# Where GpSimd clears the key buffers and adds the output bias in the prologue of an attention

**Profile.** How to read it: one execution, slowest core, us unless ns; L and a number is a source line. 1 busy time by engine, 2 the same in 40 slices (tenths; PEclk the granted TensorE clock), 3 DMA queues, 4 the chain that set the end, 5 groups by cost and what they waited for, 6 DMA issues and landing times. The chain is left out here.

```text
span 1338.6 us, 23715 instructions
## 1 busy us (share of the span) xinstructions
PE 1074.4 (80%) x9343; PEld 887.3 (66%) x9344; DVE 825.8 (62%) x1468; ACT 648.3 (48%) x1094; POOL 382.1 (29%) x319
## 2 busy tenths in 40 slices
PE   6969996997965778756999577775689957599996
PEld 5658886997962466645898247664579857366664
DVE  6786645657468559955554855995555475344443
ACT  6555514425323447862563244787265345333332
POOL 1000002013033339940000332995000030144442
PEclk9989997998987888997899788899889955699999
DMA  8040002000000000002000000000100098534431
GB/s 272 1 133 1 1 0 98 2 1 1 1 1 0 0 21 27 23 2 67 0 1 1 1 0 17 28 26 2 63 6 1 1 335 288 171 110 123 123 125 34
DMA packets 45659, 70.50 MB, mean 53 GB/s; under 512 B 5666, under 2 KB 37171, under 8 KB 45301
## 3 DMA queue, kind: packets, MB, share of 16 engines
q1 hardware_dynamic: 39224, 45.39, 10.1%
q0 software_dynamic: 4992, 19.54, 4.7%
q10 hardware_dynamic: 1344, 4.19, 0.8%
HBM read 48.10 MB, written 17.73 MB: 49 GB/s over the span
## 5 line engine op out<-in xcount | busy, mean ns | idle before, releaser
L1151 ACT COPY at_area<-at_work 128x512 f32<-128x512 f32 (+1 forms) x136 | 91.1, 708 | 94.8 <-PE at_work L1259 40.2
L52 DVE TENSOR_TENSOR ml_rT<-ml_r_in,ml_rT 128x512 fp32r<-128x512 f32 x64 | 44.2, 690 | 89.7 <-ACT ml_r_in L1573 89.5
L1572 ACT ACTIVATE ml_rT<-ml_f,cols 128x512 fp32r<-128x512 f32 x64 | 44.3, 692 | 85.2 <-PE ml_f L47 85.2
L2183 PEld LDWEIGHTS moe_dn<-moe_w,moe_aT 128*128 128x128 f32 x312 | 59.3, 190 | 25.1 <-issue 19.1
L2164 PE MATMUL moe_up<-moe_w,moe_hsT 128*128 x156 | 74.7, 602 | 0.4 <-issue 0.4
L2183 PE MATMUL moe_dn<-moe_w,moe_aT 128*128 x312 | 73.8, 380 | 0.8 <-ACT moe_aT L2206 0.8
L1299 PE MATMUL at_work<-at_Kbd,at_area 32*32 32x128 f32 x2048 | 49.7, 303 | 29.4 <-DVE at_T L1436 27.1
L1259 PE MATMUL at_work<-w_qk,at_area 128*128 128x512 f32 x128 | 64.6, 663 | 9.6 <-ACT at_area L1147 9.6
L45 PE MATMUL ml_f<-ml_w,ml_rT 128*128 128x256 f32 x256 | 71.8, 281 | 0.0
L46 PE MATMUL ml_f<-ml_w,ml_rT 128*128 128x256 f32 x256 | 71.2, 278 | 0.0
L47 PE MATMUL ml_f<-ml_w,ml_rT 128*128 128x256 f32 x256 | 71.1, 278 | 0.0
(11 more groups left out here) (321 smaller groups left out, 3347.5 us busy)
## 6 DMA issues: line engine op xcount, KB each, us to landing
moe_w<-in_moe_w SPq DMA_DIRECT2D x16, 512.0 KB, 10.6
row_dram<-X SPq DMA_DIRECT2D x16, 512.0 KB, 5.1
at_Kbd<-at_area SPq DMA_DIRECT2D x128, 32.0 KB, 1.8
ml_w_in<-in_w SPq DMA_DIRECT2D x4, 1024.0 KB, 6.3
row_dram<-moe_hrow SPq DMA_DIRECT2D x8, 512.0 KB, 7.7
X<-in_x SPq DMA_DIRECT2D x6, 512.0 KB, 9.6
rows<-mod_rows_dram SPq DMA_DIRECT2D x1, 3072.0 KB, 11.4
w_ffn<-in_w_ffn SPq DMA_DIRECT2D x1, 2048.0 KB, 15.8
```

What stands on the lines that cost most here:

```text
L1151: return act.copy(out, in_)
L1572: act.activation(rT[:, n % RING, 0, :], f1[:, n % 2, :], ACT.Relu, bias=c.cols[:, col:col + 1])
L2183: last = pe.matmul(dn[:, j % 2, 0:DM], aT[:, j % 2, m, :], w2[:, bass.ds(e, 1), m, :], start=(m == 0), stop=(m == HM // P - 1))
```

**Starting point.**

| quantity | value |
|---|---|
| time, median of 3 runs | 1339.77 us (1339.1 to 1345.51) |
| profiled execution: its own time | 1340.57 us |
| profiled execution: span | 1338.6 us |
| granted TensorE clock, mean over the span | 0.897 |
| busy PE / DVE / ACT / POOL | 80% / 62% / 48% / 29% |
| prologue of the first half, first statistics to first transposes of L1267 | about 400 to 461 us |
| turning the third batch, L1252 at 432.87 us | 1.04 us |
| wait of PE for the last copy before L1267 | 1.10 us |
| VectorE idle before L1416, first and second half | 14.44, 14.67 us |
| first DMA of keys into Kbd, first half | 469.9 us |
| second half: four L1409, first and last batch | 2.92, 7.45 us |
| second half: idle of PE before the last batch | 5.28 us |
| granted clock from 461.3 to 490 us | 0.99 |
| score matmuls (L1299) of the two loops | four slices of 33.5 us each, between 487.1 and 907.5 us |

**Reference program.**

```python
# layer 1; sa, ca, ga come from a small modulation matrix
h = _layernorm(x, axis=-1) * (1 + ca) + sa           # this is H1 in the kernel
x = x + ga * _L1_attn_ref(h, ...)

# _L1_attn_ref
skip = x
h = _layernorm(x, ln1_g, ln1_b)                      # xhat, then gain and offset
src2 = _diff_attn(h, Wq, Wk, Wv, lq1, lq2, lk1, lk2, Wo, bo)
conn = skip + src2                                   # H1 + bo + out @ Wo.T
...
# _diff_attn
q = (x @ Wq.T)... * scale; k = (x @ Wk.T)...; v = (x @ Wv.T)...
att = softmax(nan_to_num(einsum('bnqd,bnkd->bnqk', q, k)))   # over 32 heads of one token
...
return out @ Wo.T + bo
```

**Modification.** The clear of `top` and of `Kbd` on GpSimd, so far behind the second reciprocal root, moves behind the eighth. Ahead of it GpSimd now waits for `xhat_ready` of the fourth batch, and the four bias additions follow with no wait of their own.

```diff
             for n in range(8):
                 rstd(n)
-                if n == 1:
-                    order.did(pool.memset(top[:], FMAX))
-                    pool.memset(Kbd[:], 0.0).then_inc(blank, 1)
-
+
+
+            pool.wait_ge(xhat_ready, h * B + B)
+            order.did(pool.memset(top[:], FMAX))
+            pool.memset(Kbd[:], 0.0).then_inc(blank, 1)
             for b in range(B):
                 part = c.H1[:, b * TJ:(b + 1) * TJ, :]
-                pool.wait_ge(xhat_ready, h * B + b + 1)
                 pool.tensor_tensor(part, part, c.bo1[:].unsqueeze(1).broadcast_to([P, TJ, DM]),
                                    ALU.add).then_inc(bias_added, 1)
```

**Effect.** Change in run time: -1.6%.

| | before | after |
|---|---|---|
| time, median | 1339.43 us (1337.76 to 1345.51, 4 runs) | 1321.86 us (1317.15 to 1324.58, 4 runs) |
| ratio after : before | | 0.9844, 95% interval 0.9819 to 0.987 |
| profiled execution, span | 1338.6 us | 1320.5 us |
| granted TensorE clock, mean | 0.897 | 0.906 |
| busy DVE | 825.8 us | 811.0 us |

The kernel is 1.6% faster. The number of instructions is the same (23,715) and GpSimd is as busy as before, but VectorE's busy time is 14.8 us lower, although its work is the same.

What follows compares the result with a forecast made beforehand. VectorE was taken to pace both prologues, with TensorE the limit after the change. Per half, 7.06 us sooner plus 2.46 us of clock make 9.5 us; 1339.8 - 19 = 1320.8 us, predicted as 1321 us, between 1316 and 1328 us.

Steps and rivals of the forecast that it cites:

- VectorE saves 7.62 us a half: Prologue of each attention half: normalising saves 1.54 us ahead of the first batch and 6.08 us in the last.
- TensorE becomes the limit and starts its last batch 7.06 us sooner: Prologue, last batch: TensorE loses its 5.52 us wait for the batch and is itself 1.54 us early.
- The clock gives 2.46 us a half back: Prologue, last batch: without the gap that lowered TensorE's clock it takes 10.80 us, not 13.26 us.
- The later end of clear and additions is harmless: After the fourth batch: clear ends near 442.4 us, keys first spread at 469.9 us; additions read only at attention's end.
- All of it reaches the end: From prologues to kernel end: TensorE and ScalarE carry the chain on, so the full 19 us arrives.
- A worse rhythm or a lower clock in the loops behind would cost about 27 us: Attention loops: clock a tenth lower in both, ending near 1348 us; chance of a slower kernel 0.02.

**Why the prediction was right.**

The main cause of the gain is that VectorE no longer has to wait for GpSimd. Beside the bias additions the four normalising instructions of the last batch took 7.46 us, and beside the clear those of the first took 2.92 us; now both take 1.38 us. Moving the additions alone gave 14.3 us in the two prologues (1323.11 us), moving the clear alone 4.6 us (1339.09 us), and both together 18.6 us (1321.86 us, ratio 0.9844, 0.9819 to 0.987).

Point by point:

- **VectorE saves 7.62 us a half.** It did, 1.54 us in the first batch and 6.08 us in the last. That VectorE is held back whole instruction by instruction, and not merely slowed, was not in the prediction. It was shown with the additions left in place but cut into quarters: each 0.40 us instruction then took 0.81 us and not 2.44 us, and the kernel took 1328.35 us.
- **TensorE becomes the limit and starts its last batch 7.06 us sooner.** Counted from the first reciprocal root it started 6.69 and 6.76 us sooner (45.67 to 38.98 us, 45.68 to 38.92 us). This term was slightly too large. In the second half it was so from the start, as the pause there was 5.28 and not 5.52 us, which makes 6.82 us. The prediction moved TensorE's earlier batches by 1.54 us as they stood, but the first batch spent longer at the low clock: its 16 matmuls took 9.03 and 8.98 us, before 8.52 and 8.74 us.
- **The clock gives 2.46 us a half back.** It gave 2.43 and 2.68 us (13.26 to 10.83 us, 13.48 to 10.80 us). With TensorE's pause filled by idle transposes and nothing else changed, the matmuls of that batch took 7.13 and not 9.32 us, and the kernel took 1336.4 us against 1342.23 us. So it is the pause that slows them and not GpSimd, whose additions ran at the same place.
- **The later end of clear and additions is harmless.** It is: they end at 454.8 us, VectorE is idle until 456.52 us, and the keys are first spread at 463.93 us. The margin ahead of VectorE is only 1.7 us.
- **All of it reaches the end.** The prologues gave 18.56 us where 19 us were forecast. The spans differ by 18.1 us, the medians by 17.6 us, and the ratio means 17 to 24 us. That the total fits so closely is in part luck, as the stretches outside the prologues moved by +3.16, -3.98 and +1.28 us and nearly cancelled. The +3.16 us lie ahead of all that the change moves (402.42 to 408.01 us in six kernels with the same code there). The -3.98 us lie between the prologues, where TensorE's mean clock was 0.93 and not 0.91. With the additions alone moved, that stretch was 4.28 us shorter, also at 0.93, and the medians differed by 19.1 us. The prediction had no term for it, and whether the change causes it is open.
- **A worse rhythm or a lower clock in the loops behind would cost about 27 us.** It didn't come: the stretch from the prologue to the next took 274.55 us, before 278.53 us, and the mean clock rose from 0.897 to 0.906. From its first to its last score matmul the first loop took 81.6 us, before 82.9 us, and the second 83.4 us, before 82.7 us. The price was also too high. It counted eight slices of 33.5 us, 268 us, but the score matmuls of the two loops run from 487.1 to 570.0 us and from 824.8 to 907.5 us, 166 us together. A tenth of that is an estimate of at most 17 us, an end near 1338 us by the prediction's own sum.

**What to carry to other kernels.**

When an instruction of VectorE takes several times as long in one place as in another, look at what GpSimd has in flight there: the busy time of the victim hides the wait, and no wait in the profile names it. Put GpSimd's long instructions where VectorE waits for another engine anyway, or, where the order can't be changed, cut them small, as each VectorE instruction then takes about as long as one piece (0.81 us beside pieces of 0.77 us). Price the pause that the delay makes in TensorE too: the pause cost 5.5 us and the low clock behind it another 2.5 us.

**What the runs showed of the hardware that was not expected.**

The clear, which only writes, and a tensor that VectorE doesn't touch, hold VectorE back as the additions do (2.92 us in place of 1.38 us beside a clear of 1.80 us). It needs no common data.

GpSimd itself hardly suffers: an addition took 2.35 us beside VectorE, and four took 9.27 us (2.32 us each) with VectorE idle.

The way back to the full clock isn't the same from run to run. The first batch's 16 matmuls always came after a pause of 14 us or more. They took between 8.52 and 10.12 us in the traces of these kernels, and 7.13 us is their time at full clock. Windows of the kernel before show fall and rise around the pause of 5.52 us: TensorE stops at 442.57 us, the clock falls from 1.00 to 0.50 (2.4 to 1.2 GHz) near 445 us and is back near 455 us, some 7 us after the work resumed.

```profile
444.00:445.00 1.00, 0.00 (x0) 0.00 (x0) 1.00 (x1) 0.00 (x0) 1.00 (x1) 1.00 0.00 0
445.00:446.00 1.00, 0.00 (x0) 0.00 (x0) 1.00 (x2) 0.00 (x0) 1.00 (x2) 0.56 0.00 0
...
452.00:454.00 2.00, 2.00 (x4) 0.95 (x3) 0.00 (x0) 0.00 (x0) 0.00 (x0) 0.50 0.04 8
454.00:456.00 2.00, 2.00 (x4) 0.72 (x3) 0.00 (x0) 1.02 (x1) 0.00 (x0) 0.66 0.00 0
456.00:461.35 5.35, 4.25 (x11) 1.53 (x9) 0.00 (x0) 3.08 (x3) 0.00 (x0) 1.00 0.00 0
```

The Trainium skill, TensorE: Matmul & The Clock Gate, section "What's actually happening", says that the half rate is the resting state and that activity releases it; the rows agree.

The clock also fell once behind short pauses. With the additions in quarters TensorE waited only 0.73 us for the rows and 1.10 us for the copy of the last batch, and in the first half the clock fell near 448 us all the same, with the matmuls at 8.81 us. In the second half, after 0.87 and 1.10 us, it stayed up and they took 7.13 us. Why one and not the other is open. Windows of that kernel, first half, then second:

```profile
446.00:448.00 2.00, 0.90 (x9) 0.66 (x7) 0.00 (x0) 1.55 (x3) 2.00 (x4) 0.98 0.00 0
448.00:450.00 2.00, 2.00 (x3) 0.97 (x4) 0.00 (x0) 0.00 (x0) 2.00 (x4) 0.50 0.03 8
...
777.10:787.50 10.40, 8.23 (x24) 3.81 (x24) 0.00 (x0) 5.85 (x7) 8.08 (x12) 1.00 0.00 0
```
